# Expert stage of a decoder layer: GpSimd's gated halves wait for the second batch's shift, gates are spread one half later, other PSUM banks

**Profiler page.** The page is one execution under the profiler, slowest core; times in us unless marked ns, Lnnn a source line. Parts: engine busy times, 40 slices in busy tenths (PEclk is TensorE's granted clock), DMA queues, the critical chain, the costliest instruction groups (busy, mean ns, idle before and its releaser), DMA issues.

```text
span 239.1 us, 6592 instructions; the slowest of 8 cores (234.6 to 239.1 us)
## 1 busy us (share of the span) xinstructions
PE 221.2 (93%) x2633; PEld 168.2 (70%) x2633; DVE 176.2 (74%) x325; ACT 153.6 (64%) x375; POOL 137.0 (57%) x127
## 2 busy tenths in 40 slices
PE   7569969999999998999999998999978899999994
PEld 3358436675547665666666665899768899999993
DVE  2749974359985578487987877899394989899444
ACT  2748975999666345779999898988514496333000
POOL 5071692630415404567887767659799744504993
PEclk9999997999999999999999999999999999999999
DMA  6999867006296499295595960001598054550001
GB/s 148 212 319 324 284 216 299 3 0 214 88 259 110 99 132 237 46 225 93 178 189 146 307 254 3 3 3 27 93 366 354 11 175 149 211 178 3 0 3 69
DMA packets 12066, 36.03 MB, mean 151 GB/s; under 512 B 4054, under 2 KB 8022, under 8 KB 9090
## 3 DMA queue, kind: packets, MB, share of 16 engines
q1 hardware_dynamic: 12036, 35.62, 52.3%
HBM read 30.14 MB, written 0.42 MB: 128 GB/s over the span
## 4 chain that ended last, share of the span: by engine, by line
PE 44%; DVE 22%; POOL 11%; DMA 7%; issue 7%; ACT 6%; SPq 1%; POOLq 1%; DVEq 0%; ACTq 0%
PE psum L1362 30%; DVE ew_lo L945 7%; POOL acc L654 6%; DMA raw<-qkv_w 5%; DVE negm L1198 3%; POOL P_lo L640 3%; PE psum L1571 3%; DMA raw<-expert_w 2%; PE psum L1629 2%; DVE wqkv_lo L945 2%; PE psum L1409 2%; ACT P L894 2%; PE psum L1597 1%; DVE kbd L1009 1%; POOL att L634 1%
## 5 line engine op out<-in xcount | busy, mean ns | idle before, releaser
L1362 PE MATMUL psum<-nT_hi,ew_hi 128*128 128x100 f16 (+1 forms) x384 | 67.0, 221 | 1.9 <-DVE ew_lo L945 1.4
L640 POOL TENSOR_TENSOR P_lo<-P,P_hi 128x400 f16<-128x400 f32 (+1 forms) x48 | 50.9, 1071 | 30.0 <-ACT P L894 29.8
L1362 PE MATMUL psum<-nT_hi,ew_lo 128*128 128x100 f16 (+1 forms) x384 | 67.1, 221 | 0.0
L1362 PE MATMUL psum<-nT_lo,ew_hi 128*128 128x100 f16 (+1 forms) x384 | 67.1, 221 | 0.0
L945 DVE SCALAR_TENSOR_TENSOR ew_lo<-raw,ew_hi 128x512 f16<-128x512 f32 x64 | 50.1, 829 | 0.0
L687 ACT ACTIVATE ew_hi<-raw 128x512 f16<-128x512 f32 x64 | 37.0, 631 | 11.1 <-DMA raw<-expert_w 10.0
L1362 PEld LDWEIGHTS psum<-nT_hi,ew_hi 128*128 128x128 f16 x384 | 37.5, 98 | 1.6 <-issue 1.5
L1362 PEld LDWEIGHTS psum<-nT_lo,ew_hi 128*128 128x128 f16 x384 | 37.5, 98 | 0.7 <-issue 0.6
L1362 PEld LDWEIGHTS psum<-nT_hi,ew_lo 128*128 128x128 f16 x384 | 37.5, 98 | 0.0
L654 POOL TENSOR_TENSOR acc<-acc,tmp 128x400 f32<-128x400 f32 (+1 forms) x15 | 24.4, 1625 | 20.5 <-DVE tmp L1075 18.8
L1198 DVE TENSOR_REDUCE negm<-psum 100x1 f16<-100x722 f32 x32 | 29.1, 908 | 7.5 <-PE psum L1571 7.0
(11 more groups left out here) (166 smaller groups left out, 507.1 us busy)
## 6 DMA issues: line engine op xcount, KB each, us to landing
raw<-expert_w SPq DMA_DIRECT2D x16, 1024.0 KB, 6.7
raw<-xqkv_w SPq DMA_DIRECT2D x3, 1024.0 KB, 6.8
raw<-ctx SPq DMA_DIRECT2D x4, 722.0 KB, 9.1
KS<-k_hi SPq DMA_DIRECT2D x16, 180.5 KB, 4.7
raw<-qkv_w SPq DMA_DIRECT2D x2, 1024.0 KB, 12.9
KS<-k_lo SPq DMA_DIRECT2D x8, 180.5 KB, 5.7
raw<-qkv_w SPq DMA_DIRECT2D x2, 512.0 KB, 6.9
raw<-out_w SPq DMA_DIRECT2D x1, 1024.0 KB, 7.2
```

Source lines behind the costliest of these rows:

```text
L640: pool.tensor_tensor(P_lo[r][0:m, 0:HB * T], P32[n % len(P32)][0:m, :], P_hi[r][0:m, 0:HB * T], ALU.subtract).then_inc(p_los, 1)
L1362: mm = pe.matmul(dst, a, b, start=(n == 0), stop=(n == 3 * KD - 1), skip_group_check=parts > 1)
```

**Old kernel.**

| What | Value |
|---|---|
| Three timed runs | 265.82, 259.01, 240.3 us; median 259.01 |
| The profiled execution: its own time | 241.25 us |
| The same: span of the slowest core | 239.1 us (cores 234.6 to 239.1) |
| PE busy | 221.2 us, 93% |
| DVE busy | 176.2 us, 74% |
| ACT busy | 153.6 us, 64% |
| POOL busy | 137.0 us, 57% |

**Reference program.**

```python
# x: (16, 100, 512), ctx: (16, 722, 512), float32
x = x + attention(layernorm(x), qkv_w, qkv_b, out_w, out_b, decay)      # 16 heads of 32
x = x + cross_attention(layernorm(x), ctx, W_qkv, W_proj, b_proj)       # 16 heads, 722 keys
# the last part, where the diff acts; tokens = layernorm(x)
logits = tokens @ router_w.T + router_b                                  # 16 experts
probs = softmax(logits)
top_p, top_i = top_k(probs, 6)
top_p = top_p / (sum(top_p) + EPS)
gate = scatter top_p to its experts                                      # (tokens, 16)
acc = maximum(sum(gate), EPS)
for e in range(16):
    out = out + tokens @ expert_w[e] * gate[:, e:e+1]                    # 512 x 512 each
x = x + out / acc + EPS * sum(top_p)
```

**Change tried.** GpSimd waits for both shifts of the third layer norm before its sixteen gated operations of entry 0. TensorE spreads the gates before half 4 of entry 1 in place of half 3, and transposes the residual behind half 4, into bank 6 of its own. Half 3 moves from bank 7 to the bank of the ring that the last ring unit leaves, half 4 from bank 6 to bank 7, and waits follow the banks.

```diff
-OWN_BANK = {("G", 0): 2, ("I", 0): 3, ("E", 5): 4, ("T", 1): 5}
+OWN_BANK = {("G", 0): 2, ("I", 0): 3, ("E", 5): 4, ("T", 1): 5, ("I", 1): 6}
 RING = [u for u in FILL if u not in OWN_BANK]
+LAST_RING = RING.index(("R", 1)) % 2
...
-HALF_BANKS = (2, 3, 4, 7, 6, 5, 2, 3)
+HALF_BANKS = (2, 3, 4, 1 - LAST_RING, 7, 5, 2, 3)
+GATES_BEHIND = 4
...
-GATE_GROUPS = (..., (RING.index(("R", 1)) % 2, 0, range(15, E)))
+GATE_GROUPS = (..., (LAST_RING, 0, range(15, E)))
...
+            pool.wait_ge(ln3.shift, LB)
             pool.wait_ge(gate_ld[0], 16)
             filled(pool, ("I", 0))
             for e in range(NH):
...
             for e in range(NH):
                 bk = HALF_BANKS[e]
-                if e == 3:
+                if e == GATES_BEHIND:
                     spread_gates()
+                elif e == GATES_BEHIND + 1:
+                    pe.wait_ge(gate_ev, 2)
                     fill("tail6")
                 for k, (gate_bank, _, _) in enumerate(GATE_GROUPS):
-                    if e >= 3 and gate_bank == bk:
+                    if e >= GATES_BEHIND and gate_bank == bk:
                         pe.wait_ge(gate_ev, k + 1)
+                if bk == 1 - LAST_RING:
+                    pe.wait_ge(plain_ev, NH)
                 if bk in HALF_BANKS[:e]:
                     pe.wait_ge(half_mul, HALF_BANKS.index(bk) + 1)
...
                     pe.wait_ge(gate_ev, len(GATE_GROUPS))
+                    pe.wait_ge(half_mul, HALF_BANKS.index(1 - LAST_RING) + 1)
```

More of the change, by code:

```diff
@@ L155 @@
 LAST_BANKS = (2, 2, 3, 0)
-GATE_GROUPS = ((7, 0, range(0, 5)), (6, 0, range(5, 10)), (5, 0, range(10, 15)), (RING.index(("R", 1)) % 2, 0, range(15, E)))
+GATE_GROUPS = ((7, 0, range(0, 5)), (6, 0, range(5, 10)), (5, 0, range(10, 15)), (LAST_RING, 0, range(15, E)))
 def decoder_layer(nc, x_in, ctx_in, qkv_w, out_w, xqkv_w, xproj_w, router_w, expert_w, qk_bias, row_bias, decay,
```

**After the run.** Change in run time: +1.5%.

The change makes the kernel slower: the ratio of the time after to the time before is 1.0149, 95% interval 1.0099 to 1.0199. Before it took 240.30 and 239.74 us, and 241.25 in the profiled execution; after, 242.17 to 245.68 us (median 243.62).

What follows compares the result with a forecast made beforehand. TensorE was taken to bound the expert stage; 1.8 us late less 1.0 of slack made 0.8 us longer, or zero if VectorE caught up half its delay. Forecast: no change, 241 us from 241.25, range 238.0 to 262.0.

Steps and rivals of the forecast that it cites:

- a sum of +0.8 us: At expert 12, the end: 1.8 us late less 1.0 of slack; net zero if VectorE catches up half its delay.
- the shift would come 2.4 us earlier: Layer norm shift on VectorE: with GpSimd waiting, splits and shift run alone, so the shift comes 2.4 us earlier.
- 1.2 us given back to ScalarE's wait for GpSimd's first addition: ScalarE's copy of plain half 6 waits for that addition, so the second entry's halves begin only some 1.2 us earlier.
- VectorE's copy into acc would come 1.8 us later: Residual transposed behind half 4: the copy moves from 193.05 to about 194.9 us, about 1.8 later.
- every VectorE step behind that copy moves by the same 1.8 us: VectorE from the copy into acc up to the first full multiplication at 217.73 us: each step about 1.8 us later.
- 1.0 us of slack at expert 12's bank: TensorE reached expert 12 near 219.7 us, 1.0 us behind the first full multiplication's end (218.71), absorbing 1.0 of the delay.
- GpSimd's work beside VectorE's router chain: GpSimd's sixteen operations at about 177 to 195 us slow VectorE's router chain and splits; first full multiplication 5 us late: 246 us.

**Why the prediction was wrong.**

The prediction was no change, 241 us, by a sum of +0.8 us; the changed kernel is 1.5% slower (1.0099 to 1.0199). The main cause: VectorE's first full multiplication (of expert 8, for both entries), from which GpSimd's seven additions follow each other at 0.13 us or less to the end, comes 2.6 us later: it ends 48.8 us after the start of VectorE's last `attT_lo` operation, the last step ahead of the changed part, in place of 46.2 (all times with + count from there). Two waits hold it. GpSimd's gated work, moved behind the shift of the second entry's layer norm, ends too late and keeps the two `tmp` buffers that VectorE multiplies the halves into (a half being one of experts 0 to 7 for the second entry); and VectorE's copy of the residual into `acc` comes later because TensorE transposes the residual behind half 4. Either alone costs 2.4 to 2.6 us, and they overlap rather than add: with GpSimd's wait for the shifts as the only change the multiplication ended at +48.8, with the gates' and the residual's new order and the new banks but without that wait at +48.6, with both at +48.8.

Point by point:

- **That the shift would come 2.4 us earlier, with 1.2 us given back to ScalarE's wait for GpSimd's first addition.** Right: the shift ended at +4.70 in place of +7.07, the router logits started at +9.35 in place of +10.52, and between them ScalarE's copy of a plain half waited 1.5 us for that addition.
- **That VectorE's copy into acc would come 1.8 us later.** Right in kind, too large: 1.23 us (+21.75 against +20.52). The residual's place is the reason: with its transposes put ahead of half 4 the copy came at +20.0. The prediction moved the copy but not what else holds the multiplications behind it.
- **That every VectorE step behind that copy moves by the same 1.8 us.** This step failed. The copy was 1.23 us late and the first full multiplication 2.6. The prediction put the wait for the `tmp` buffers (a multiplication into one of two waits for the addition before the last) at nothing, without a word. It had GpSimd's sixteen operations end at about 195 us, which is +22.5 on that core, just in time; they ended at +24.2, because four splits of VectorE (low float16 parts of expert weights) fell beside one addition, which took 3.51 us in place of 1.03. With four of the sixteen operations cut to one token, the multiplication came back by 1.4 us (to +47.4) and the end by 1.4 us (to +65.8).
- **That 1.0 us of slack at expert 12's bank would take up part of it** (TensorE's first product of expert 12 waits for the first full multiplication, and was reckoned to come 1.0 us behind it). This step failed too. The sum came out 1.8 us short of the measured 2.6: 1.4 for the `tmp` buffers, 1.0 for this slack, less 0.6 for the copy taken too late. The slack was TensorE's, and in the kernel before it was 0.36 us on core 4 and not 1.0: expert 12's first product started at 219.07 us, the multiplication had ended at 218.71. GpSimd's additions from the first full multiplication to the end have none: 18.3 us from that multiplication's end to VectorE's last operation, on all cores of both profiles. The prediction took TensorE, never idle from 215 to 220 us, for what bounds the stage; the chain of waits there runs through GpSimd.
- **The wait ahead of expert 8,** which the prediction didn't name: half 3 now lies in expert 8's bank pair, and TensorE stands still there for 2.5 us. It cost nothing. With VectorE's split of expert 9 put behind its multiplication of half 3 that wait went, and the first full multiplication ended at +48.9 all the same.
- **GpSimd's work beside VectorE's router chain,** the prediction's strongest way to slower: from the logits to the gates' low part took 6.1 us in place of 7.1, so this was not the cost; the splits behind it slowed GpSimd, and not GpSimd them.

The sum, had it been right: 1.23 for the copy, 1.41 for the `tmp` buffers, no slack, makes 2.64 us; the slowest core's time rose by about 3.6 us in the median (243.6 against 240.0 us, the mean of the two runs of before). The rest is put down, without an experiment, to cores where TensorE also had a hole: on cores 1, 3, 4 and 6 of the profiled run the last operation came at +68.7, +70.9, +70.3 and +67.6 in place of +67.1. What such a hole seems to wait for stands in the last section, a block of instructions that lands late; why this kernel's profile has more of them was not isolated.

With the residual put ahead of half 4 and four gated operations cut short, the rest of the change kept, the first full multiplication ended at +45.7 (+47.4 with the operations cut short alone) and the last operation at +64.0, 0.5 us ahead of the kernel before, on the four of eight cores without a hole. So the two waits account for the whole 2.6 us, and the earlier shift is worth about half a microsecond at the end once neither stands in its way; a kernel that gets there with the whole computation was not tried.

**What to carry to other kernels.**

Work of an engine off the critical path can be put off only as far as its buffers and counters allow: ask which wait names its last operations, not only its first, and what of its neighbour's work it will then lie beside. When an engine is busy all the time, look in the chain of waits whether another one behind it is busy without a gap as well; slack at the first is no slack at the second. Two waits that end at nearly the same time hide each other, so undoing one of them can show nothing (the residual put ahead of half 4 alone left the first full multiplication at +48.8), and the whole cost is only told by undoing both.

**What the runs showed of the hardware.**

GpSimd and VectorE hold each other up, and not always in the same way. In the kernel before, three splits of VectorE in a row beside GpSimd's work took 3.56 us, one of them 1.52 where one of four without it takes 0.62, and GpSimd's operations there took up to 1.48 us in place of 1.03. In the changed kernel four splits in a row took 2.48 us as if alone, and GpSimd's addition 3.51 us, 1.03 plus all of the 2.48. The first full addition shows it again, 4.08 us beside four splits and 1.89 otherwise. The Trainium skill, "SBUF — State Buffer", section "SBUF: two separate sides", has it that the two engines share one port pair under an exclusive lock, "not a bandwidth split": of a GpSimd operation that reads SBUF and a VectorE operation with two SBUF inputs, as the splits are, the one that starts first holds it for its whole instruction. The trace agrees in that the addition took its own time and all of the splits'. But it was held up through four instructions of VectorE in a row, though by the profile it began 0.13 us ahead of the first of them, with an earlier operation of VectorE still running. What decides whether the two engines take turns was not isolated.

Where TensorE was idle for 2.9 us in the middle of an expert's products, with no wait that the profile names, the DMA engines were fully busy, and the granted clock then fell to 0.50. The wait and the stretches, core 4 of the changed kernel:

```profile
PE psum L1365 <- issue: 2.9, 1, 2.9
```

```profile
176.00:178.00 2.00, 2.00 (x46) 2.00 (x44) 0.00 (x0) 0.79 (x1) 1.91 (x2) 1.00 0.99 355
178.00:180.00 2.00, 0.33 (x8) 0.22 (x6) 0.57 (x1) 0.90 (x2) 1.92 (x3) 1.00 1.06 320
180.00:182.00 2.00, 0.80 (x11) 0.80 (x10) 0.00 (x0) 0.02 (x1) 1.92 (x3) 0.71 0.95 381
182.00:184.00 2.00, 2.00 (x27) 2.00 (x27) 0.91 (x6) 0.70 (x2) 1.92 (x3) 0.50 0.99 418
```

Such holes come and go with the run: four cores of eight had one of 1.5 to 4.2 us ahead of the logits in the changed kernel's profile, one had one of 0.7 us in that of the kernel before, and in that of the kernel with GpSimd's wait alone none was over 0.7 us. The kept traces show what they end with. The profile of the changed kernel has a DMA queue for instructions, with 21 packets and 0.34 MB:

```profile
q8 instruction: 21, 0.34, 0.6%
```

These holes always lie ahead of the same matrix product, the 1811th. In all 64 core traces of the eight profiles that product starts 1.26 us or more behind the last landing on this queue, and on the thirteen cores with a hole of over 0.5 us there it starts 1.28 to 1.50 us behind it. Shorter holes, up to 1.3 us, lie 127 products later, 1.24 us or more behind a landing too. So a hole seems to end when a block of TensorE's instructions has come; that the busy DMA engines are what delays the block is likely and not shown, as no run changed either.

What a fall of the clock costs depends on where it falls. In the changed kernel it fell behind a wait of 2.5 us ahead of expert 8, and core 7 still ended at +67.1. With expert 9's split one half later it fell behind a wait of 3.3 us ahead of expert 12, and core 0 ended at +70.4; core 3 of the same profile, behind a wait of 3.0 us there, kept its clock at 1.00 and ended at +67.2.
